# High and low halves of x1 in one tile: turning back per batch, channel mixing in column and row groups of the array

## The chip, the cores and the metric

The kernel runs on the 8 cores of one Trainium2 chip. Each core works on its own 16 of the 128 batches and exchanges nothing with the others. The metric is the device time of the slowest core, in microseconds. In the text PE is TensorE, DVE VectorE, ACT ScalarE, POOL GpSimd and SP SyncE.

## What is computed

The input x is (128, 64, 1024): batch, channel, time. Four steps follow, each added to its input:

```python
# L0: a long convolution per channel, masked by a length per batch (kernel = sum of 64 damped oscillations)
y = irfft(rfft(u_m, n=2*L) * rfft(kernel, n=2*L))[..., :L] + u_m * D[:, None]
x = x + y * mask[:, None, :]
# L1, L2: a rank-16 adapter per batch along the time axis (A, B gathered by two index vectors)
Bx = einsum('bni,bri->bnr', x, B[ids]);  x = x + einsum('bnr,bor->bno', Bx, A[ids])
# L3: a 64x64 channel matrix and a bias per batch, gathered by a third index vector
x = x + einsum('bct,bcd->bdt', x, weights[subjects]) + transpose(biases[subjects])
```

## The kernel before

**The convolutions.** x1 = x + L0(x) is made channel by channel with time on the partitions. The convolution is a product with a Toeplitz matrix that is loaded for each of the 64 channels from a table in DRAM into one half of the partitions of `toep` (SP's queue) and copied to the other half by DVE (`copy_rows`, line 687). PE (`convolve`, line 841) multiplies 24 times per channel: high x high, high x low and low x high of fp16 halves. Four channels make a chunk. The loop over 16 chunks (from line 753 on DVE, 501 on ACT, 404 on POOL) is written out by hand. For each chunk DVE keeps the masked result (`keep`, line 707), ACT writes the fp16 high part of x1 (`high_x1`, line 480) and DVE the low part (`low_x1`, line 712), into `x1h` and `x1l` of shape [time 128, 8, 16 batches, 64 channels]. POOL subtracts for the low part of x (`low_x`, line 351) and issues loads.

**Work beside the convolutions.** The same loops hold the preparation of the adapters, at chunks set by tables: B is turned on PE (line 852) and split into `bth` and `btl` (lines 462, 717), A is turned (860) and split (470, 722), the products of one layer's B with the other's A are made (`join`, 873) and written into the small matrices `mix` (`keep_mix`, line 736, four writes per four batches, at chunks 8, 10, 12 and 14). A itself is split into `a_hl` (476 on ACT, 728 on DVE): for a pair's batches 32 + 32 rows, 64 rows high in one half of the partitions and 64 rows low in the other, the halves changing places with the pair's number. The identity is added to the channel matrices (`add_identity`, line 696, two operations), and the result `iw`, block-diagonal per pair of batches ([128, 8 pairs, 128], cleared by POOL), is split into `iwh` (458) and `iwl` (413).

**The tail.** Once the last x1l is there, eight pairs of batches are mixed. For each pair:

- `down` (line 909): z = x1 times B, 24 products (8 time blocks, three products of halves) into one accumulation. DVE scales z on its way to SBUF (`scale_z`, 792).
- q (line 921): zf (64 columns) times iw, fp32. ACT copies it (532). m (line 925): mix times qf, fp32, 64 rows. ACT writes its high part qh (538), DVE its low part ql into the half of the partitions where A's low rows do not stand (800).
- `turn_back` (line 897): x1 back to channels on the partitions, 16 products with the identity (8 blocks, high then low added in PSUM). ACT writes the high part of the turned tile (527), DVE the low part (786). The turned tiles have two places in PSUM, used in turn.
- the mixing (939, 943, 944): per half of 512 times, iwh x high, iwh x low, iwl x high, qh x a_hl and ql x a_hl, each 128x128 weights by 512 columns, in one accumulation. ACT adds the bias to the lower half of the times (542), DVE to the upper (807), and SP stores 512 KB.

On PE the order of pair p is q(p), turn back(p+1), m(p), down(p+1), mixing(p). On ACT it is qf(p), high of turned(p+1), qh(p), output(p); on DVE ql(p), low of turned(p+1), scale z(p+1), output(p).

## Time and profile before

| | |
|---|---|
| median of 3 runs | 226.17 us (225.24 to 227.77) |
| the profiled execution | 225.69 us |
| its slowest core | span 223.9 us (the others 221.1 to 223.8) |
| PE busy | 134.8 us, 60% |
| DVE busy | 169.0 us, 75% |
| ACT busy | 70.7 us, 32% |
| POOL busy | 72.1 us, 32% |

"Busy" is the time in which at least one instruction of the engine ran. Columns of the arrays that are not used don't show in it, nor does the clock that was granted to PE. A line such as L841 is a line of the kernel.

### The profile page before, as it was taken

Reading aid. Unit: us, or ns where it says so; the run is one execution under the profiler, and the core shown is the slowest. Engines: PE = TensorE matmul, PEld = TensorE weight load, DVE = VectorE, ACT = ScalarE, POOL = GpSimd, SP = SyncE. Lnnn points to the kernel's source line nnn. Section 1 sums busy time; section 2 is a strip of 40 time slices with the busy share of each in tenths; the row PEclk is TensorE's granted clock in tenths of the full one; section 3 lists DMA queues with packets and bytes.
Section 4 is the critical chain, followed back from the end, with each engine's and each line's share of the span. In section 5 each row is a group of like instructions: output and inputs, shape, how many; then the busy total and the mean of one; then the engine's idle time right before and its main releaser. Section 6 shows DMA issues by size and latency. Waiting matters only on the chain.

```text
span 223.9 us, 5425 instructions; the slowest of 8 cores (221.1 to 223.9 us)
## 1 busy us (share of the span) xinstructions
PE 134.8 (60%) x2352; PEld 117.3 (52%) x2352; DVE 169.0 (75%) x275; ACT 70.7 (32%) x106; POOL 72.1 (32%) x65
## 2 busy tenths in 40 slices
PE   0000100631486519948694996857967399999982
PEld 0000000631486519948694996747966386556640
DVE  1899796999939993999499799699899824554441
ACT  2135053006401831254322224213331134334441
POOL 1578794665681096050063053080000000000000
PEclk9999999995558555996999599997999859999998
DMA  4996149725798635999999999997530001222233
GB/s 106 247 341 154 40 163 217 179 32 149 204 259 205 161 100 121 264 236 236 227 191 273 276 188 257 228 235 177 161 95 3 0 3 74 113 97 94 98 136 145
DMA packets 14010, 36.31 MB, mean 162 GB/s; under 512 B 5346, under 2 KB 5538, under 8 KB 13986
## 3 DMA queue, kind: packets, MB, share of 16 engines
q1 hardware_dynamic: 8850, 25.49, 44.6%
q0 software_dynamic: 2992, 10.23, 16.7%
q10 hardware_dynamic: 2144, 0.25, 0.9%
q8 instruction: 18, 0.29, 0.6%
q14 instruction: 6, 0.05, 0.1%
HBM read 31.47 MB, written 4.49 MB: 161 GB/s over the span
## 4 chain that ended last, share of the span: by engine, by line
DVE 51%; PE 30%; issue 8%; ACT 4%; POOL 2%; DMA 1%; ACTq 1%; SPq 0%; DVEq 0%
DVE toep L687 16%; PE ps L841 8%; DVE a_hl L728 5%; PE ps L939 5%; DVE xt L707 4%; PE ps L897 4%; PE ps L860 3%; PE ps L909 3%; DVE x1l L712 3%; DVE k_rounded L627 3%; DVE k_cu L650 2%; PE ps L944 2%; PE ps L925 2%; PE ps L943 2%; DVE work L574 1%
## 5 line engine op out<-in xcount | busy, mean ns | idle before, releaser
L841 PE MATMUL ps<-xh,toep 128*128 128x128 f16 (+7 forms) x1024 | 72.7, 211 | 28.0 <-DVE toep L687 25.2
L841 PEld LDWEIGHTS ps<-xh,toep 128*128 128x128 f16 x1024 | 68.3, 108 | 29.9 <-issue 15.2
L841 PE MATMUL ps<-xl,toep 128*128 128x128 f16 (+7 forms) x512 | 69.5, 211 | 0.1
L687 DVE COPY toep<-toep 64x2048 f16<-64x2048 f16 x64 | 52.5, 820 | 1.9
L841 PEld LDWEIGHTS ps<-xl,toep 128*128 128x128 f16 x512 | 51.8, 108 | 0.2 <-issue 0.2
L819 PE MATMUL ps<-k_v,k_u 128*32 128x32 f32 x128 | 2.6, 243 | 49.2 <-DVE k_v L656 49.2
L819 PEld LDWEIGHTS ps<-k_v,k_u 128*32 128x32 f32 x128 | 2.1, 153 | 49.4 <-issue 26.9
L480 ACT ACTIVATE x1h<-xt 128x512 f16<-128x512 f32 x16 | 10.0, 628 | 42.3 <-DVE xt L707 42.2
L707 DVE COPY_PREDICATED xt<-mask,ps 128x512 f32<-128x512 uint8 x16 | 11.8, 738 | 14.4 <-PE ps L841 14.1
L351 POOL TENSOR_TENSOR xl<-x_back,xh 128x1024 f16<-128x1024 f32 x8 | 17.2, 2145 | 1.2 <-ACT xh L432 1.1
L370 POOL DMA_DIRECT2D xt<-in_x x5 | 3.0, 608 | 42.0 <-DVE x1l L712 42.0
L728 DVE SCALAR_TENSOR_TENSOR a_hl<-work,a_hl 64x1024 f16<-64x1024 f32 x8 | 14.5, 1818 | 0.2
L712 DVE TENSOR_TENSOR x1l<-xt,x1h 128x512 f16<-128x512 f32 x16 | 12.0, 751 | 0.6
L800 DVE TENSOR_TENSOR ql<-ps,qh 64x128 f16<-64x128 f32 x8 | 2.3, 289 | 13.4 <-ACT qh L538 13.4
L786 DVE TENSOR_TENSOR toep<-ps,toep 128x1024 f16<-128x1024 f32 x8 | 9.7, 1215 | 2.6 <-ACT toep L527 2.5
L542 ACT ACTIVATE toep<-ps,wn 128x512 f32<-128x512 f32 x8 | 5.5, 687 | 17.4 <-PE ps L944 17.4
L527 ACT ACTIVATE toep<-ps 128x1024 f16<-128x1024 f32 x8 | 8.2, 1023 | 8.4 <-PE ps L897 8.4
L860 PE MATMUL ps<-const,work 128*128 128x64 f32 x64 | 9.2, 304 | 2.4 <-DVE btl L717 2.4
L432 ACT ACTIVATE xh<-x_back 128x1024 f16<-128x1024 f32 x8 | 8.4, 1046 | 7.2 <-DMA x_back<-in_x_back 6.1
L807 DVE TENSOR_SCALAR toep<-ps,wn 128x512 f32<-128x512 f32 x8 | 6.0, 750 | 5.6 <-PE ps L944 5.6
L860 PEld LDWEIGHTS ps<-const,work 128*128 128x128 f32 x64 | 8.7, 219 | 2.6 <-issue 2.6
L346 POOL TENSOR_TENSOR k_su<-k_su,par 128x640 f32<-128x640 f32 (+1 forms) x3 | 4.3, 1438 | 17.7 <-ACT k_cu L437 17.7
(134 smaller groups left out, 313.6 us busy)
## 6 DMA issues: line engine op xcount, KB each, us to landing
toep<-k_rows SPq DMA_DIRECT2D x64, 272.0 KB, 6.9
out<-toep SPq DMA_DIRECT2D x8, 512.0 KB, 2.7
x_back<-in_x_back POOLq DMA_DIRECT2D x6, 512.0 KB, 9.5
xt<-in_x POOLq DMA_DIRECT2D x5, 512.0 KB, 8.2
xt<-in_x SPq DMA_DIRECT2D x3, 512.0 KB, 9.7
x_back<-in_x_back SPq DMA_DIRECT2D x2, 512.0 KB, 6.8
const<-in_consts SPq DMA_DIRECT2D x1, 288.0 KB
mix<-in_consts SPq DMA_DIRECT2D x1, 256.0 KB
```

The costliest lines, as they stand in the source:

```text
L351: GP.tensor_tensor(m.xl[:, n % XHS, :, :], m.x_back[:, n % XBS, :, :], m.xh[:, n % XHS, :, :], ALU.subtract).then_inc(xl_ready, 1)
L432: S.activation(m.xh[:, n % XHS, :, :], m.x_back[:, n % XBS, :, :], ACT.Copy).then_inc(xh_ready, 1)
L480: S.activation(by_time(m.x1h, n), x_chunk(n), ACT.Copy).then_inc(x1h_ready, 1)
L687: V.tensor_copy(to, of).then_inc(table_copied, 1)
L707: V.copy_predicated(x_chunk(n), m.mask[:].rearrange("p j b h -> p (j b) h"), conv_bank(n).rearrange("p (h t) -> p t h", h=BANK_CH)).then_i ...
L712: V.tensor_tensor(by_time(m.x1l, n), x_chunk(n), by_time(m.x1h, n), ALU.subtract).then_inc(x1l_ready, 1)
L728: V.scalar_tensor_tensor(m.a_hl[others, p, :], m.a_s[rows, p // 2 % 2, :], A_SCALE, m.a_hl[rows, p, :], ALU.mult, ALU.subtract).then_inc(a ...
L786: V.tensor_tensor(m.xnl[:, p % 2, :], turned(p), m.xnh[:, p % 2, :], ALU.subtract).then_inc(xnl_ready, 1)
L841: last = PE.matmul(to[:, d * B:JB], m.toep[:, h % TS, cols, part], xs[:, slot, h % XC, 0:JB - d * B], start=(d == 0 and part == 0 and xs i ...
L860: last = PE.matmul(turned_a[:, j, :, :], m.a_s[:, k % 2, j * P:(j + 1) * P], const(m, "ident_a").rearrange("p (b l r) -> p b l r", b=4, l= ...
L897: last = PE.matmul(turned(p)[:, j * P:(j + 1) * P], xs[:, j, 2 * p:2 * p + 2, :].rearrange("p b h -> p (b h)"), m.ident[:], start=start, s ...
L939: PE.matmul(ps[:, 4 + half, :], w[:, p, :], xs[:, p % 2, cut], start=(i == 0), stop=False)
```

## The change

- `x1h` and `x1l` become one tile `x1` with the high and the low half of a batch side by side: [128, 8, 16, 2, 64]. `bth` and `btl` likewise become `bt`.
- `down` multiplies, per batch, the 128 columns high and low by the 64 columns high and low of B: 8 products per batch, 16 per pair. z is then 128 columns, all four combinations, copied as it is (`keep_z`).
- q is zf (128 columns) times `iw`, which now holds the channel matrix twice, in both halves of the partitions, per batch and not block-diagonal. DVE scales q and masks what belongs to the other batch (`scale_q`, in place of ACT's copy). `mix` has 128 rows, so its load and `keep_mix` are doubled.
- `turn_back` gives, per batch, one tile of 128 rows: 64 high and 64 low. There is no addition in PSUM and no split afterwards; ACT copies the first batch's (`keep_first`), DVE the second's (`keep_second`). Both batches fill the four banks, so there is one place for a pair, not two.
- the mixing: iwh (both halves of the rows) in column halves of the array, one for each batch, the terms with iwl and ql in quarters of 64 rows and 64 columns, the two row halves in different banks, and qh full. A's high rows now lie in the upper half of the partitions for every pair and the low rows in the lower. For every other pair ACT therefore writes the high part twice, the second time where DVE then subtracts it in place.
- on PE the order of pair p becomes down(p+1), m(p), turn back(p+1), mixing(p), q(p+1). On DVE: scale q(p), ql(p), z(p+1), second of turned(p+1), output(p). On ACT: qh(p), first of turned(p+1), output(p).

```diff
+    m.x1 = sb("x1", [P, J, B, 2, H], F16)
+    m.x1h, m.x1l = m.x1[:, :, :, 0, :], m.x1[:, :, :, 1, :]
...
+    m.bt = sb("bt", [P, J, B, 2, 2 * R], F16)
...
+    m.mix = sb("mix", [P, PAIRS, 2, 4 * R], F32)
...
+    m.iw = sb("iw", [P, B, H], F32)
+    m.iwh = sb("iwh", [P, B, H], F16)
+    m.iwl = sb("iwl", [H, B, H], F16)
+    m.zf = sb("zf", [P, P], F32)
+    m.qf = sb("qf", [P, P], F32)
...
+    m.xn = m.toep[:, 2:4, :, :].rearrange("p s t a -> p s (t a)")[:, :, 0:2 * L].rearrange("p s (b t) -> p s b t", b=2)
...
-                GP.memset(m.iw[:], 0.0).then_inc(iw_cleared, 1)
-                GP.memset(m.ql[:], 0.0).then_inc(ql_cleared, 1)
...
                 def high_a(p):
                     act.wait_ge(a_gathered[p // 2 % 2], 16 * (p // 4 + 1))
+                    own = own_rows(p)
+                    S.activation(m.a_hl[HALF:P, p, :], m.a_s[own, p // 2 % 2, :], ACT.Copy, scale=A_SCALE).then_inc(ah_ready, 1)
+                    if own.start == 0:
+                        S.activation(m.a_hl[own, p, :], m.a_s[own, p // 2 % 2, :], ACT.Copy, scale=A_SCALE).then_inc(ah_ready, 1)
...
-                for p in range(PAIRS):
-                    act.wait_ge(q_done, p + 1)
-                    S.activation(m.qf[:], ps_q, ACT.Copy).then_inc(qf_ready, 1)
-                    if p + 1 < PAIRS:
-                        high_turned(p + 1)
+                for p in range(PAIRS):
                     act.wait_ge(m_done, p + 1)
                     if p:
                         act.wait_ge(mixed_done, p)
                     S.activation(m.qh[:], ps_m, ACT.Copy).then_inc(qh_ready, 1)
+                    if p + 1 < PAIRS:
+                        keep_first(p + 1)
...
                     for b in range(2):
                         half = slice(H * b, H * (b + 1))
+                        for copy in range(2):
+                            V.tensor_tensor(pairs[H * copy:H * (copy + 1), :, b, :], m.wn[half, :, 0:H],
+                                            const(m, "eye2", half).unsqueeze(1).broadcast_to([H, PAIRS, H]), ALU.add).then_inc(identity_added, 1)
...
                         p, own = 2 * k + b // 2, 2 * R * (b % 2)
+                        for row in (2 * own, 2 * own + 2 * R):
+                            V.tensor_scalar(m.mix[row:row + R, p, :, own + R:own + 2 * R],
...
+                keep_z(0)
+                keep_second(0)
                 for p in range(PAIRS):
+                    scale_q(p)
                     dve.wait_ge(qh_ready, p + 1)
+                    V.tensor_tensor(m.ql[HALF:P], ps_m[HALF:P], m.qh[HALF:P], ALU.subtract).then_inc(ql_ready, 1)
                     if p + 1 < PAIRS:
+                        keep_z(p + 1)
+                        keep_second(p + 1)
                     dve.wait_ge(mixed_done, p + 1)
...
+                    for b in range(2):
+                        for j in range(J):
+                            last = PE.matmul(turned(b)[:, j * P:(j + 1) * P], m.x1[:, j, 2 * p + b, :, :].rearrange("p s h -> p (s h)"),
+                                             m.ident[:], start=True, stop=True)
...
+                    for b in range(2):
+                        for j in range(J):
+                            last = PE.matmul(ps[:, 6, 4 * R * b:4 * R * (b + 1)], m.x1[:, j, 2 * p + b, :, :].rearrange("p s h -> p (s h)"),
+                                             m.bt[:, j, 2 * p + b, :, :].rearrange("p s r -> p (s r)"), start=(j == 0), stop=(j == J - 1))
...
                     for half in range(2):
+                        for b in range(2):
+                            PE.matmul(ps[own[b], 4 + half, :], m.iwh[:, 2 * p + b, :], m.xn[:, p % 2, b, cuts[half]],
+                                      start=True, stop=False, skip_group_check=True)
                     pe.wait_ge(ql_ready, p + 1)
+
+                    def low_terms(half, stop):
+                        for b in range(2):
+                            PE.matmul(ps[own[b], 4 + half, :], m.iwl[:, 2 * p + b, :], m.xn[0:H, p % 2, b, cuts[half]],
+                                      start=False, stop=stop, skip_group_check=True)
+                            last = PE.matmul(ps[own[b], 5 - half, :], m.ql[HALF:P, own[b]], m.a_hl[HALF:P, p, cuts[1 - half]],
+                                             start=False, stop=stop, skip_group_check=True)
+                        return last
+
+                    low_terms(0, False).then_inc(first_lows_added, 1)
                     for half in range(2):
+                        PE.matmul(ps[:, 4 + half, :], m.qh[:], m.a_hl[:, p, cuts[half]], start=False, stop=False, skip_group_check=True)
+                    pe.wait_ge(first_lows_added, p + 1)
+                    last = low_terms(1, True)
                     last.then_inc(mixed_done, 1)
+                    if p + 1 < PAIRS:
+                        mix_q(p + 1)
```

## Rows read from the trace of the kernel before

**Rows 1.** The page, the chain that ended last, shares of the span by engine

```profile
DVE 51%; PE 30%; issue 8%; ACT 4%; POOL 2%; DMA 1%; ACTq 1%; SPq 0%; DVEq 0%
```

**Rows 2.** The chain in order of time, tail: start us, us, what

```profile
178.53 1.46 PE ps L909 x24
...
187.96 1.00 PE ps L897 x16
188.96 0.42 PE ps L925 x2
...
216.67 0.27 ACT qf L532
...
216.98 0.48 PE ps L925 x2
```

**Rows 3.** Cut into stretches: us, busy PE, PEld, DVE, ACT, POOL, granted clock, DMA

```profile
178.50:187.40 8.90, 8.87 (x94) 6.79 (x94) 3.00 (x5) 2.37 (x4) 0.00 (x0) 0.68 0.01 2
...
196.90:215.90 19.00, 19.00 (x217) 11.91 (x216) 9.39 (x16) 8.14 (x16) 0.00 (x0) 1.00 0.27 112
```

**Rows 4.** Timeline of PE, one pair: start us, us, what

```profile
196.70 0.38 PE L944 MATMUL ps<-a_hl,ql 128*128 128x512 f16 x1
197.01 0.43 PE L921 MATMUL ps<-iw,zf 128*64 128x128 f32 x2
197.38 0.23 PE L897 MATMUL ps<-ident,x1h 128*128 128x128 f16 x1
...
198.79 0.20 PE L909 MATMUL ps<-bth,x1h 128*128 128x64 f16 x1
...
199.50 0.60 PE L939 MATMUL ps<-toep,iwh 128*128 128x512 f16 x2
...
201.44 0.38 PE L944 MATMUL ps<-a_hl,ql 128*128 128x512 f16 x1
```

**Rows 5.** Groups by shape: busy us, mean ns of one, idle before

```profile
L786 DVE TENSOR_TENSOR toep<-ps,toep 128x1024 f16<-128x1024 f32 x8 | 9.7, 1215 | 2.6 <-ACT toep L527 2.5
...
L819 PE MATMUL ps<-k_v,k_u 128*32 128x32 f32 x128 | 2.6, 243 | 49.2 <-DVE k_v L656 49.2
```

**Rows 6.** Timeline of PE at 41 us and at 92 us

```profile
41.07 0.66 PE L819 MATMUL ps<-k_v,k_u 128*32 128x32 f32 x32 [13.45 <-DVE k_v L656]
...
41.95 0.31 PE L841 MATMUL ps<-xl,toep 128*128 128x128 f16 x1
42.06 0.41 PE L841 MATMUL ps<-xh,toep 128*128 128x128 f16 x2
...
92.13 0.17 PE L841 MATMUL ps<-xh,toep 128*128 128x16 f16 x1
92.16 2.03 PE L852 MATMUL ps<-const,b_s 128*128 128x128 f32 x16
```

**Rows 7.** Timeline of DVE in the tail

```profile
201.86 0.75 DVE L807 TENSOR_SCALAR toep<-ps,wn 128x512 f32<-128x512 f32 x1 [0.48 <-PE ps L944]
...
217.81 0.29 DVE L800 TENSOR_TENSOR ql<-ps,qh 64x128 f16<-64x128 f32 x1 [0.98 <-ACT qh L538]
```

**Rows 8.** Timeline of ACT, DVE and POOL beside the convolutions

```profile
93.76 1.06 ACT L476 ACTIVATE a_hl<-work 64x1024 f16<-64x1024 f32 x1 [4.08 <-issue]
...
123.44 1.41 DVE L696 TENSOR_TENSOR iw<-wn,const 64x512 f32<-64x512 f32 x2
...
126.99 0.73 DVE L707 COPY_PREDICATED xt<-mask,ps 128x512 f32<-128x512 uint8 x1 [1.42 <-PE ps L841]
...
131.12 0.83 DVE L736 TENSOR_SCALAR mix<-ps 16x32 f32<-16x32 f32 x4
...
132.81 2.15 POOL L351 TENSOR_TENSOR xl<-x_back,xh 128x1024 f16<-128x1024 f32 x1
...
133.47 3.49 DVE L687 COPY toep<-toep 64x2048 f16<-64x2048 f16 x3
...
146.81 4.83 DVE L728 SCALAR_TENSOR_TENSOR a_hl<-work,a_hl 64x1024 f16<-64x1024 f32 x1
```

## What I expect

> **What bounds the kernel now.** I read the page first. The chain that ended last [rows 1] is DVE for half of the span and PE for under a third, so I split the span. Up to 178.5 us the 64 convolutions run, and DVE (the copies of line 687, and whatever is queued among them) is seldom idle; behind that lies the tail, in which eight pairs of batches are mixed. The chain of the tail [rows 2] is PE from the first product (line 909, at 178.53) to the last: one pair's second product (line 925) starts at 188.96, the last pair's at 216.98. The cut into stretches [rows 3] shows PE busy without a gap from 196.9 to 215.9 at the full clock, DVE half of that time, ACT less. A pair takes 4.74 us: line 944 ends one at 196.70 and the next at 201.44 [rows 4]. So a pair costs what PE does in it, and anything that takes PE work away is gain until DVE or a wait comes up behind it.
>
> The pair before, in starts [rows 4]: q (line 921) 0.37, turning back (16 products of 128 columns) 1.00 [rows 2], m 0.42 [rows 2], down (24 products of 64 columns, 0.03 apart) 0.71, ten products of 512 columns at 0.215 each = 2.15, small rests beside them.
>
> **What the tail gains on PE.** Down goes from 24 products to 16: 0.24 off. Turning back stays 16 products of 128 columns. The ten 512-column products become 2 full ones, 4 in column halves (128x64) and 8 in quarters (64x64). If halves run in twos and quarters in fours, that is 2 + 2 + 2 = 6 passes, 1.29 us for 2.15.
>
> Do they run beside each other? Line 819 is the one place where the kernel already uses column groups: 32 products of 32 fp32 columns, each in the column group of its block, take 0.66 us in all, 0.24 of which is the last one's own duration, so they start (0.66 - 0.24) / 31 = 13.5 ns apart [rows 5, 6]. Just behind it a product of 128 columns takes 0.107 us (41.95 to 42.06 [rows 6], the 1.2 GHz level), so 32 columns one after the other need 27 ns at least. Column groups therefore do overlap, moving operands from different tiles included. Row groups (two row halves at once, into two PSUM banks) stand in no row; their cost is 0 to one more pass for each of the two quarter sets: 0 to 0.43 a pair. I take 0, as the groups in the other direction overlap.
>
> **What the tiling costs.** A 512-column product starts at 196.70, its columns are through at 196.915, and q starts only at 197.01: 0.095 of nothing [rows 4]. q fills 64 columns of the array. Where the tiling stays 128x128 there is no such rest, though the type changes: a 16-column fp16 product at 92.13 is followed by an fp32 one at 92.16 [rows 6]. So a change of tiling costs about 0.095. Before there are four in a pair (into and out of q, into and out of m, which has 64 rows). After, q and m are both 128x128 and these four go, while five come: into halves, into quarters, out of them, into quarters, out again at q. Beyond that comes the weight load, which nothing hides behind such a rest: q takes 0.37 from its start to the next line's; 0.095 of that is the rest at its end and 2 x 0.107 its two fp32 products of 128 columns (two clocks a column), which leaves 0.06. I take 0.15 for each of the three steps into a smaller tiling and 0.10 for the step back to the full array ahead of the qh products: 0.55 a pair within the mixing. From below: 0.10 in all, if the array fills one tile while another drains; from above 0.8, twice 0.095 for each of the four.
>
> The Trainium skill (TensorEngine Tiling (Array Packing), Key Properties) says that a change of tiling mode, not of the tile alone, drains TensorE. The trace agrees, with 0.095 us. By that page's speedups alone (twice for a dimension of 64) a pair would take 0.55 us less than by its drain. The same page's Restrictions say that column tiling switches Fast Weight Load off, which would show as weight loads that are no longer hidden; in the trace a weight load of 64 columns shows 0.06 (q, above), and the sum has 0.05 a step for it.
>
> **What comes up behind PE.** The new PE work of a pair is q 0.32, down 0.47, m 0.32 (0.42 less its step), turning 0.90 (1.00 less its step), mixing 1.29 + 0.55, a step 0.10: 3.95. But a ring closes first. DVE now scales q (line 921's result), and in its queue that stands behind the upper half of the output of the pair before; m waits for it. The ring: m 0.32, turning back 0.90, mixing 1.84, then 0.20 from the last column (201.44 + 0.215) to DVE's start (201.86) [rows 7], output half 0.75 [rows 7], scaling 0.29 (128 columns, as ql at 217.81 [rows 7]), 0.04 to PE (ACT's qf ends at 216.94, m starts at 216.98 [rows 2]). Sum 4.34 us. PE waits about 0.4 of it. The other work of DVE in the ring fits: ql and z end 0.5 us after turning back has ended, and the copy of the second batch (1.22, as line 786 [rows 5]) starts then and ends about when the mixing does. ACT loses qf and has time over.
>
> So 6 rings from the second m to the last take 26.0 instead of 216.98 - 188.96 = 28.0 [rows 2]: 2.0 off. The start: before, 10.4 us from 178.53 to the second m, most of it at the slow clock (granted 0.68 up to 187.4 [rows 3]). After: down 16 x 0.053 = 0.86, turning 1.70, 0.35 to DVE less a column pass, whose copy of the second batch (1.22) now stands ahead of the scaling (0.29): m at 4.35; m 0.5, turning 1.3 (the clock rises within it, as it rose about 5.7 after the start before), mixing 1.84, and 1.28 to the next m: 9.3, 1.1 off. The last pair: before, 6.9 from its m to the end. After, m to ql's input is 0.83 as now, and the first 512-column products have to wait for qh too, which eats what six passes save: 0 off. The tail together: **3.1 us off**.
>
> **What the convolutions pay.** All of this is DVE work queued among the copies that feed PE.
> - The mix tables: four bursts of 4 small writes become 8, 0.21 each (0.83 for four [rows 8]). The third and the fourth burst (162 and 174 us) lie in a stretch where DVE has no gap: 0.83 each, in full. The second (146) stands ahead of a DVE operation that sits blocked until GpSimd's subtractions are over (4.83 for 1.22 [rows 8]): 0. The first is odd. GpSimd's subtraction starts at 132.81 and lasts 2.15 [rows 8]; a copy that comes into it takes until its end (the three at 133.47 take 3.49 for 2.13 [rows 8]). With 8 writes the copy right behind them starts at 131.12 + 2 x 0.83 + 0.03 = 132.81, the same moment. If it gets in first, GpSimd waits for it and the later copies come out 0.7 late; if not, it comes out when the subtraction ends and everything behind it 1.5 late. I take 1.1.
> - Adding the identity: 2 to 4 operations, 1.41 more [rows 8]; behind it DVE waits 1.42 for PE at 126.99 [rows 8]. That cover just hides it: 0, and 1.4 if it is gone.
> - ACT writes the high part of A twice for every other pair, 1.05 more. The one at 93.76 delays the next table, but the DVE operation behind that one (the low part of A) then stands blocked behind a GpSimd subtraction, as the one at 146.81 does [rows 8]: 0, from above 0.95. The other three lie where ACT, busy a third of the span, only waits for DVE.
> - Fewer memsets on GpSimd (1.3 us), a larger table load on SP's queue (256 KB more, in a stretch with idle DMA), other strides at the same size: 0.
>
> Together **2.8 us on**, from 2.4 to 5.1.
>
> **The sum.** 3.1 off, 2.8 on: 0.3 off. The profiled execution took 225.69, 0.5 under the median of 226.17, so 225.4 on its own scale and 225.9 on the median's; I say 225.5, nearer the first, whose rows I used. About 1% (2.3 us) is what a measurement of this kernel can tell from no change.
>
> **Rivals.**
> - *Likeliest, 0.47:* as summed. Its own range, with 0.35 to 0.7 for the tiling steps of a pair and 2.4 to 3.6 for the convolutions: 224.0 to 227.5.
> - *The steps cost little, 0.26:* the array refills under the drain, 0.10 to 0.3 a pair, and the first burst loses only 0.7. Eight times 0.35 is 2.8 off more: 222.3. For it: the 32-column products start 7 to 14 ns apart with their loads. Against it: each of the old steps shows its 0.095 [rows 4].
> - *Row groups do not overlap, 0.14:* each quarter set takes two passes; 0.43 x 8 = 3.4 on: 228.9, slower. It decides from 0.37 a pair on (228.4). No row speaks for or against it. The Trainium skill (same page, Gotcha 1: PSUM Pressure) says that row tiles cannot use one PSUM bank at once; the new code gives the two row halves different banks, so the rule is kept.
> - *DVE's covers fall, 0.08:* the identity's 1.4 and ACT's 0.95 come through: 227.9, the upper edge of within 1%.
> - *The clock, 0.05:* PE now rests 0.4 in each ring and 0.1 at each step. If the granted clock fell to the lower level, the 512-column passes alone would cost 1.3 more a pair: 235 and over. Against it: between 196.9 and 215.9 PE had its four rests a pair and the clock stayed at 1.00 [rows 3].
>
> Faster by over 1%: the second case and a little of the first, 0.30. Slower by over 1%: the third, the fifth, and parts of the fourth and first, 0.26. Within: 0.44. The range reaches to the second case and to the third: 222.3 to 228.9.
>
> **What the new profile would show.** The starts of the quarter products of a set: within 0.05 us of each other if row groups overlap, 0.2 apart in twos if not. The time between two m products: 4.3 if the ring is right, under 4.0 if steps are cheap, 4.7 and over in the third case; what ends PE's wait ahead of m: DVE's scaling. The first product of the tail (178.53 now): 181.3 if the convolutions pay 2.8, and the length of the copy behind the first mix burst tells who got in first. The DVE wait of 1.42 at 126.99 should be gone. A tail that starts no later, or a clock under 1.00 in its middle, would make the prediction wrong.

## The result: 1.2% slower, and the profile after

The kernel after takes 228.81 us (median of 19 runs, 227.07 to 229.58), the kernel before 226.53 (19 runs beside them): ratio 1.0118, 95% interval [1.0092, 1.0144]. The ratio leaves out four runs of the kernel before that lay over 1.5% above its fastest one. I had said 225.5 us, within 1% of before and slightly faster. The time lies in my range, at its upper edge; the sign is wrong.

Page of the kernel after, slowest core:

```profile
span 227.0 us, 5393 instructions; the slowest of 8 cores (223.7 to 227.0 us)
...
PE 129.9 (57%) x2320; PEld 114.7 (51%) x2320; DVE 178.7 (79%) x301; ACT 74.9 (33%) x102; POOL 71.0 (31%) x63
...
DVE 54%; PE 27%; issue 9%; ACT 4%; DMA 1%; ACTq 1%; POOL 1%; SPq 0%; DVEq 0%
```

PE lost 5 us of busy time and DVE gained nearly 10. In [rows 1] DVE had 51% of the chain and PE 30%; now it is 54 and 27.

**Where it went.** For each chunk I took the start of `keep` (DVE, L707 before, L705 after) as the median over the eight cores, and for the tail its first product. The right column is what had been added by then:

| point | before, us | after, us | added by then |
|---|---|---|---|
| chunk 0 | 54.65 | 55.47 | 0.82 |
| chunk 2 | 75.50 | 76.33 | 0.83 |
| chunk 3 | 87.50 | 90.49 | 2.99 |
| chunk 7 | 115.62 | 118.43 | 2.81 |
| chunk 8 | 125.62 | 129.54 | 3.92 |
| chunk 10 | 140.61 | 146.26 | 5.65 |
| chunk 12 | 156.89 | 162.56 | 5.67 |
| chunk 13 | 163.85 | 170.40 | 6.55 |
| chunk 15 | 175.21 | 182.69 | 7.48 |
| first product of the tail | 177.38 | 184.87 | 7.49 |

So the convolutions pay 7.5, not 2.8, in these two executions. The tail itself takes 41.3 us (median) for 45.2: 4.0 off, not 3.1.

**The tail.** Timeline of PE in the kernel after, one pair:

```profile
206.09 0.40 PE L957 MATMUL ps<-toep,iwl 64*64 64x512 f16 x1
206.09 0.40 PE L959 MATMUL ps<-a_hl,ql 64*64 64x512 f16 x1
206.10 0.40 PE L957 MATMUL ps<-toep,iwl 64*64 64x512 f16 x1
206.10 0.40 PE L959 MATMUL ps<-a_hl,ql 64*64 64x512 f16 x1
206.43 0.49 PE L923 MATMUL ps<-iw,zf 128*128 128x128 f32 x2
206.76 0.63 PE L914 MATMUL ps<-bt,x 128*128 128x64 f16 x16
207.56 0.49 PE L935 MATMUL ps<-qf,mix 128*128 128x128 f32 x2 [0.17 <-DVE qf L797]
207.88 1.06 PE L902 MATMUL ps<-ident,x 128*128 128x128 f16 x16
208.87 0.62 PE L951 MATMUL ps<-toep,iwh 128*64 128x512 f16 x4
209.42 0.40 PE L957 MATMUL ps<-toep,iwl 64*64 64x512 f16 x1
...
209.76 0.60 PE L965 MATMUL ps<-a_hl,qh 128*128 128x512 f16 x2
210.30 0.40 PE L957 MATMUL ps<-toep,iwl 64*64 64x512 f16 x1
...
210.64 0.49 PE L923 MATMUL ps<-iw,zf 128*128 128x128 f32 x2
```

Timeline of DVE over the same pair:

```profile
206.56 0.75 DVE L811 TENSOR_SCALAR toep<-ps,wn 128x512 f32<-128x512 f32 x1 [0.56 <-PE ps L959]
207.22 0.28 DVE L797 TENSOR_TENSOR qf<-ps,const 128x128 f32<-128x128 f32 x1
...
208.98 1.23 DVE L787 CAST toep<-ps 128x1024 f16<-128x1024 f32 x1
210.76 0.75 DVE L811 TENSOR_SCALAR toep<-ps,wn 128x512 f32<-128x512 f32 x1 [0.56 <-PE ps L959]
```

Four quarter products start within 0.01 us, and 0.34 after the first of them the next tiling begins (206.09 to 206.43): one pass of 0.215 and a step. Column and row groups overlap in full. From the last column of turning back (about 208.77, since its 0.99 ends in a step) to the last column of the mixing (210.30 + 0.215) it is 1.75, so 0.46 for four steps; I had 1.29 + 0.55 = 1.84. From one pair's m to the next it is 4.21 us, on all cores, for 4.68 before; what ends PE's wait is DVE's scaling, behind the output half, as forecast (4.34).

Cut into stretches, same core: us, busy PE, PEld, DVE, ACT, POOL, granted clock, DMA:

```profile
185.70:194.90 9.20, 8.88 (x100) 7.07 (x100) 4.48 (x8) 3.01 (x4) 0.00 (x0) 0.68 0.01 2
194.90:219.90 25.00, 23.75 (x284) 14.46 (x284) 16.13 (x30) 11.94 (x18) 0.00 (x0) 1.00 0.31 127
```

The clock is as in [rows 3]: 0.68 at the start, 1.00 from there on, rests of PE or not. When it rises differs by core: 5.4 to 6.0 us after the first product on most, 3.2 to 3.9 on the others, in both kernels. The start of the tail is about 1 us shorter on the latter: 9.3 for 10.3 to the second m before, 8.1 to 8.5 for 9.2 after. So medians of single executions scatter: the tail of the kernel before takes 45.2 here and 44.6 in the ninth run.

**The convolutions.** Timeline of DVE in the kernel after at chunk 3, core 3, then POOL in the same stretch:

```profile
82.46 0.82 DVE L651 TENSOR_TENSOR k_u<-k_cu,k_eu 128x640 f32<-128x640 f32 x1
83.21 3.09 DVE L653 TENSOR_TENSOR k_v<-k_tv,k_ev 128x640 f32<-128x640 f32 x1
86.33 0.69 DVE L684 COPY toep<-toep 64x2048 f16<-64x2048 f16 x1
```

```profile
83.47 2.13 POOL L350 TENSOR_TENSOR xl<-x_back,xh 128x1024 f16<-128x1024 f32 x1
```

DVE's last product of the table takes 3.09 us instead of 0.82, until POOL's subtraction is over; the Toeplitz copy behind it and all of chunk 3 wait. That is the 2.2 at chunk 3. Seven cores pay it (on core 7, where k_u is held up, the increment is 15.90); core 2 does not (12.27 us from chunk 2 to chunk 3, for 12.0 before). And at the first mix burst, core 7, DVE and then POOL:

```profile
126.64 2.84 DVE L694 TENSOR_TENSOR iw<-wn,const 64x512 f32<-64x512 f32 x4
...
133.78 0.68 DVE L720 TENSOR_TENSOR atl<-ps,ath 128x512 f16<-128x512 f32 x1
134.38 1.70 DVE L735 TENSOR_SCALAR mix<-ps 16x32 f32<-16x32 f32 x8
136.11 2.58 DVE L684 COPY toep<-toep 64x2048 f16<-64x2048 f16 x1
138.73 0.74 DVE L705 COPY_PREDICATED xt<-mask,ps 128x512 f32<-128x512 uint8 x1
```

```profile
135.98 2.15 POOL L350 TENSOR_TENSOR xl<-x_back,xh 128x1024 f16<-128x1024 f32 x1
```

POOL got in 0.13 ahead of the copy, which takes 2.58 for 0.69. So it is on all eight cores (ahead by 0.09 to 0.14, the copy 2.6).

### The profile page after: what moved, and what is told of

It is laid out like the page before. It is cut to its first block, busy times and chain, and to the rows that moved or that the text cites. A ratio compares the mean times of both kernels' runs of the same rounds, so it can differ in the third digit from the quotient of the medians.

```text
span 227.0 us, 5393 instructions; the slowest of 8 cores (223.7 to 227.0 us)
## 1 busy us (share of the span) xinstructions
PE 129.9 (57%) x2320; PEld 114.7 (51%) x2320; DVE 178.7 (79%) x301; ACT 74.9 (33%) x102; POOL 71.0 (31%) x63
## 4 chain that ended last, share of the span: by engine, by line
DVE 54%; PE 27%; issue 9%; ACT 4%; DMA 1%; ACTq 1%; POOL 1%; SPq 0%; DVEq 0%
DVE toep L684 15%; PE ps L845 10%; DVE a_hl L726 4%; PE ps L902 4%; DVE xt L705 4%; DVE x L710 3%; DVE k_rounded L624 3%; DVE toep L811 3%; PE ps L957 2%; DVE mix L735 2%; DVE k_cu L647 2%; PE ps L951 2%; PE ps L965 2%; PE ps L935 2%; PE ps L877 2%
## 5 line engine op out<-in xcount | busy, mean ns | idle before, releaser
L684 DVE COPY toep<-toep 64x2048 f16<-64x2048 f16 x64 | 55.6, 869 | 2.0
L479 ACT ACTIVATE x<-xt 128x512 f16<-128x512 f32 x16 | 10.0, 628 | 47.7 <-DVE xt L705 47.6
L705 DVE COPY_PREDICATED xt<-mask,ps 128x512 f32<-128x512 uint8 x16 | 11.8, 737 | 12.1 <-PE ps L845 11.8
L726 DVE SCALAR_TENSOR_TENSOR a_hl<-work,a_hl 64x1024 f16<-64x1024 f32 x8 | 12.5, 1557 | 0.2
L710 DVE TENSOR_TENSOR x<-xt,x 128x512 f16<-128x512 f32 x16 | 11.1, 692 | 0.6
L787 DVE CAST toep<-ps 128x1024 f16<-128x1024 f32 x8 | 9.8, 1226 | 1.8 <-PE ps L902 1.8
L473 ACT ACTIVATE a_hl<-work 64x1024 f16<-64x1024 f32 x8 | 8.4, 1055 | 5.2 <-issue 5.0
L902 PE MATMUL ps<-ident,x 128*128 128x128 f16 x128 | 9.7, 237 | 0.0
L864 PE MATMUL ps<-const,work 128*128 128x64 f32 x64 | 8.5, 288 | 1.6 <-DVE bt L715 1.6
L902 PEld LDWEIGHTS ps<-ident,x 128*128 128x128 f16 x128 | 9.0, 108 | 0.1
```

Source lines behind the costliest of these rows:

```text
L479: S.activation(by_time(m.x1h, n), x_chunk(n), ACT.Copy).then_inc(x1h_ready, 1)
L684: V.tensor_copy(to, of).then_inc(table_copied, 1)
L705: V.copy_predicated(x_chunk(n), m.mask[:].rearrange("p j b h -> p (j b) h"), conv_bank(n).rearrange("p (h t) -> p t h", h=BANK_CH)).then_i ...
L710: V.tensor_tensor(by_time(m.x1l, n), x_chunk(n), by_time(m.x1h, n), ALU.subtract).then_inc(x1l_ready, 1)
L726: V.scalar_tensor_tensor(m.a_hl[0:HALF, p, :], m.a_s[own, p // 2 % 2, :], A_SCALE, m.a_hl[own, p, :], ALU.mult, ALU.subtract).then_inc(al_ ...
L787: V.tensor_copy(m.xn[:, p % 2, 1, :], turned(1)).then_inc(xn1_ready, 1)
```

## The experiments

Each ratio is to runs of the kernel before made beside it. The increment into a chunk is the time from the start of the preceding chunk's `keep` to its own; where no core is named it is the median over the eight cores of one profiled execution.

**1. The wider table and the larger load, on the kernel before.**

```diff
-           ("z_scale", 4 * R), ("mix", 4 * R), ...
+           ("z_scale", 4 * R), ("spare", 4 * R), ("mix", 4 * R), ...
...
-    m.mix = sb("mix", [4 * R, PAIRS, 2, 4 * R], F32)
+    m.mix = sb("mix", [P, PAIRS, 2, 4 * R], F32)
```

> The kernel before with only the larger tables: the constant table gets 64 more columns (rows of 749 instead of 685 numbers) and the mix table is loaded into 128 rows instead of 64; nothing reads the added parts. In the changed kernel the first masked result (chunk 0) came 0.8 us later and the one of chunk 3 3.0 us later than before, ahead of any added DVE work. Theory A (the larger loads delay the first small table load, on which DVE's first index computation waits, and the shift of all of DVE against GpSimd then makes copies fall into GpSimd's subtractions): chunk 0 later by 0.8, chunk 3 by 1 to 3, the whole run 0.8 to 3 us slower than before. Rival B (the loads are hidden, the loss comes from the missing memsets of GpSimd or from chance): chunk 0 and the run as before, within 0.3 us.

Measured: ratio 1.0038 [0.9996, 1.0079]; chunk 0 at 55.46 (+0.81), increment into chunk 3 11.99, first product of the tail +1.07. So the 0.8 ahead of chunk 0 comes with the tables, and the 2.2 at chunk 3 does not: that half of theory A failed. The interval of the ratio still holds 1.

**2. The memset of `iw` put back, on the kernel after.**

```diff
+                GP.memset(m.iw[:], 0.0).then_inc(iw_cleared, 1)
                 GP.memset(m.ath[:], 0.0)...
```

> The changed kernel with GpSimd's clearing of iw put back at its old place (0.95 us, needed for nothing but its time). Theory A (the 2.2 us lost between chunks 2 and 3 come from where DVE's operations fall against GpSimd's, and the missing memset moved them): 1 to 2 us faster than the changed kernel, which was 2.7 over the kernel before, so 0.7 to 1.7 us over before. Rival B (only the early shift matters, or GpSimd's own lateness is the bound): as the changed kernel or up to 1 us slower.

Measured: the increment into chunk 3 (14.18 in after) is 12.0 to 12.3 again on seven cores, the first product of the tail comes at 183.15 for 184.87, and the median span falls from 225.8 to 224.0. But the eighth core had 16.04, and the time is 229.3, ratio 1.0162 [1.0092, 1.0233]. On that core the order was upset earlier, DVE being late itself (core 4, DVE, then POOL):

```profile
77.27 5.95 DVE L685 COPY toep<-toep 64x2048 f16<-64x2048 f16 x3
...
84.72 2.96 DVE L652 TENSOR_TENSOR k_u<-k_cu,k_eu 128x640 f32<-128x640 f32 x1
```

```profile
79.20 1.71 POOL L346 TENSOR_TENSOR k_cu<-k_cu,par 128x640 f32<-128x640 f32 x1
...
84.85 2.13 POOL L350 TENSOR_TENSOR xl<-x_back,xh 128x1024 f16<-128x1024 f32 x1
```

The memset was a spacer between two operations that hold each other up when they meet: on most cores it is enough. The metric is the slowest core, and one of eight suffices: in all four executions the slowest stands 1.3 to 2.7 us over the next. So the memset gives its time back on most cores, and the kernel is no faster for it.

**3. The doubled DVE work left out.** The identity is added in two operations over all 128 partitions, so each half of `iw` holds the matrix of one batch and not of both, and a mix burst writes four times, so the second copy of its rows is missing. The output is not the reference's.

```diff
-                        for copy in range(2):
-                            V.tensor_tensor(pairs[H * copy:H * (copy + 1), :, b, :], ...
+                        V.tensor_tensor(pairs[:, :, b, :], m.wn[:, :, 0:H], ...
-                        for row in (2 * own, 2 * own + 2 * R):
+                        for row in (2 * own,):
```

> The changed kernel without the doubled DVE work: the identity is added in two operations over all 128 partitions instead of four over 64 (each half of iw then holds one batch's matrix, not both, so the output is not the reference's), and each mix burst writes 4 times, not 8 (the second copy of the mix rows is left out). Theory A (the added DVE work queued among the copies costs 0.87 in each of the last two bursts, about 2 at the first, 0 to 1 at the identity): 3.5 to 4.8 us faster than the changed kernel, so 0.8 to 2.1 us faster than the kernel before. Rival B (the loss beside the convolutions comes mostly from the other parts): 1.7 us faster than the changed kernel, which is the last two bursts alone, so still 1 us slower than before.

Measured: 0.9886 [0.9818, 0.9955]; first product of the tail at 179.52, 5.35 us earlier than in after. By increments (after / here): chunk 8 11.11 / 10.07, chunk 9 8.51 / 5.60, chunk 10 8.26 / 9.19, chunks 13 and 15 7.84 / 6.97 and 6.53 / 5.66. From chunk 7 to the tail that is 4.2 us, by the medians of the starts. By increments the parts are: identity about 1, first burst 2.91 - 0.93 = 1.98, third and fourth 0.87 each; they add up to 0.5 more, as medians need not add up. The remaining 1.1 arose ahead of chunk 7, where the two kernels do the same.

**4. The doubled work done by ACT.** DVE writes one half, ACT copies it to the other; nothing is left out.

```diff
+                    for b in range(2):
+                        S.activation(pairs[H * (1 - b):H * (2 - b), :, b, :], pairs[H * b:H * (b + 1), :, b, :], ACT.Copy)
...
+                        S.activation(m.mix[row:row + R, p, ...], m.mix[2 * own:2 * own + R, p, ...], ACT.Copy)
```

> The changed kernel with the doubled work given to ACT: DVE adds the identity twice and writes each mix burst 4 times, as in the kernel before, and ACT, which is busy a third of the time, copies the second rows from SBUF. The output is complete. Theory A: as the run without the doubled work, within 0.7 us, so 0.3 to 2.1 us faster than the kernel before. Rival B (ACT's copies, 12 to 16 small ones and two of 64x512, get onto the path through the high parts of x1 and the turned B): 1 to 2 us less gained than in the run without the doubled work.

Measured: 0.9923 [0.9892, 0.9954]; first product of the tail at 179.61, increments 9.99, 5.60, 9.18, 6.97, 5.66 as in the third. The burst is short again, and the copies behind it meet the subtraction as they did in [rows 8] (core 7, DVE, then POOL). `keep`, which reads PSUM, is not held up beside it:

```profile
131.75 0.83 DVE L750 TENSOR_SCALAR mix<-ps 16x32 f32<-16x32 f32 x4
...
133.21 0.74 DVE L720 COPY_PREDICATED xt<-mask,ps 128x512 f32<-128x512 uint8 x1
133.97 3.54 DVE L700 COPY toep<-toep 64x2048 f16<-64x2048 f16 x3
```

```profile
133.35 2.16 POOL L351 TENSOR_TENSOR xl<-x_back,xh 128x1024 f16<-128x1024 f32 x1
```

The change as such is faster than before by 0.8% once its extra writes leave DVE.

**5. POOL waits for the table before its memsets**, on top of the fourth, so that its subtraction cannot meet DVE's products.

```diff
+                gp.wait_ge(tables_ready, 8)
                 GP.memset(m.ath[:], 0.0)...
```

> The run with the doubled work on ACT, and in it GpSimd waits, ahead of its two memsets and its fourth subtraction, until DVE has made the last tables of the convolution kernels. Theory A (without the memset of iw that subtraction starts in the same moment as DVE's last table product, at about 7.1 us behind chunk 2, and the product then takes 2.9 to 3.1 us for 0.8): that product takes 0.8 on every core, chunk 3 follows chunk 2 by 12.0 us or less for 14.1 to 15.9, the run 1.5 to 3 us faster than with the doubled work on ACT alone. Rival B (the delay only moves to the next wait, since GpSimd's later work comes later): within 0.7 us of it.

Measured: the increment into chunk 3 is 11.7 to 12.0 on every core (14.18 in the fourth), so what made DVE's product long was POOL's subtraction. But chunk 5 costs 9.69 for 8.86 and chunk 6 9.01 for 7.59, and the ratio is 0.9958 [0.9927, 0.9989], no better than the fourth's. At chunk 6 DVE waits for PE, 3.46 us for 1.87 on core 3. PE stands still there in the middle of a channel, where no wait of the program is (core 3, PE):

```profile
108.17 0.19 PE L861 MATMUL ps<-xl,toep 128*128 128x64 f16 x1
110.98 0.25 PE L861 MATMUL ps<-xh,toep 128*128 128x64 f16 x2 [2.62 <-issue]
```

Stops of this kind stand in all fourteen traces, before and after included, and always ahead of the same products: the 347th, 728th, 855th, 1235th and 1362nd above all (chunks 2, 5, 6, 10 and 11), which lie about 127 or a multiple of it apart. Each such stop over 0.5 us ends 1.2 to 1.8 us after a packet of 16 KB on the instruction queue has landed. So PE has come to code that is not loaded yet. In the fifth run the stops ahead of the 728th and the 855th take 1.5 to 3.8 us and 0.4 to 2.7 us, on all eight cores; in the fourth there is one, of 0.78 us on one core. What the early DVE gained at chunk 3 was spent waiting for code. Why the code landed later here than in the kernel before, where the stop ahead of the 728th is at most 0.5 us, stays open.

**6. The ring opened**: q(p+1) is scaled ahead of the output half of pair p, on the kernel after.

```diff
+                scale_q(0)
                 for p in range(PAIRS):
-                    scale_q(p)
...
+                        scale_q(p + 1)
                     dve.wait_ge(mixed_done, p + 1)
```

> The changed kernel, but DVE scales q of the next pair ahead of the output half of the pair before. Theory A (the tail's 4.21 us a pair are a ring through DVE: m, turning back, mixing, output half, scaling): the output half (0.67 from its start to the scaling's) leaves the ring and q's product (0.1 step and 0.32) and 0.2 of latency enter it, so about 4.0 a pair, 0.2 to 0.3 less, 1.5 to 2 us over the tail. Rival B (PE alone sets the pace, its wait ahead of m is only apparent): 4.21 as in the changed kernel. Beside the convolutions nothing changes.

Measured: m follows m after 3.95 us instead of 4.21, on all cores; the tail takes 38.7 (median) for 41.3; ratio 1.0052 [1.0017, 1.0087], where after has 1.0118. Seven rings of 0.26 are 1.8 of these 2.6 us; most of the rest is the start, at which the clock rose earlier on five cores here and on two in after.

**7. The table back at 685 columns**, on top of the fourth.

```diff
-           ("ident_b", P), ("ident_a", P))
+           ("ident_b", P), ("ident_a", 4 * R))
...
```

> The run with the doubled work on ACT, with the constant table back at 685 numbers a row (the second identity matrix stored as the 64 columns that are read). The mix table's load stays at 128 rows. In the run of the kernel before with only the larger tables, chunk 0 came 0.81 us later. Theory A (the table's longer rows or its larger second load delay the small first load, on which DVE's first index computation waits): chunk 0 at 54.65 as before, 0.8 us earlier, and the run 0.8 faster than with the doubled work on ACT alone. Rival B (the mix table's load of 512 KB is the cause): chunk 0 stays at 55.4.

Measured: chunk 0 at 55.81, not earlier; 0.9921 [0.9890, 0.9953], as the fourth. The first theory, that the number of columns in a row is what matters, fell.

**8. Fourth to seventh together.** No new edit, but that `scale_q(0)` stands ahead of the first `keep_second`.

> All four together: doubled work on ACT, GpSimd waiting for the last tables, scaling of q ahead of the output half (and, for the first pair, ahead of the copy of the turned tile), table rows at 685 numbers. The output is complete. Theory A (the four are independent parts of the time): the sum of their gains, 4 to 6 us faster than the kernel before, 220 to 222 us. Rival B (a gain ahead moves DVE against GpSimd so that other operations collide): 2 us or more of the sum is missing.

Measured: 222.56 us, 0.9852 [0.9810, 0.9893]: faster than both kernels, 1.5% under before, but 0.6 us over the top of what I expected. The tail takes 38.6. PE stands for code as in the fifth run, up to 3.5 us.

**9. The kernel before once more**, for its first loads.

> The kernel before, once more, with a profile. Disputed: the 0.8 us by which chunk 0 comes later (54.65 us in the trace of before as median over the cores, 55.4 to 55.8 in every trace with the changed tables). Theory A: the larger loads make it late: then this run's chunk 0 is again at 54.6 to 54.8 and VectorE's first idx operation starts at 4.2 us. Rival B: the first trace was an execution in which the first loads landed early, and the kernels do not differ: then chunk 0 is here at 55.4 to 55.8 and the idx operation at 5.0 to 5.3. The increment into chunk 3 stays at 12.0 by both.

Measured: 226.13 us, chunk 0 at 54.64, the first idx operation at 4.26 us (median; 3.72 to 5.47 over the cores). So the early chunk 0 was no accident of one trace. Into chunk 3 all cores take 12.0 to 12.3. Here is the space that the memsets kept (core 3, DVE, then POOL):

```profile
82.62 0.82 DVE L656 TENSOR_TENSOR k_v<-k_tv,k_ev 128x640 f32<-128x640 f32 x1
```

```profile
80.93 0.94 POOL L400 MEMSET iw<- 128x1024 f32 x1
...
83.60 0.85 POOL L403 MEMSET ql<- 128x256 f16 x1
84.41 0.58 POOL L370 DMA_DIRECT2D xt<-in_x  x1
85.01 2.15 POOL L351 TENSOR_TENSOR xl<-x_back,xh 128x1024 f16<-128x1024 f32 x1
```

**10. The mixing matrix over 128 rows alone**, on the kernel before.

```diff
-    consts[0:4 * R, COL["mix"]].unsqueeze(1).broadcast_to([4 * R, 2 * PAIRS, 4 * R])
+    consts[:, COL["mix"]].unsqueeze(1).broadcast_to([P, 2 * PAIRS, 4 * R])
```

> The kernel before with only the mixing matrix loaded over 128 rows (512 KB for 256 KB), tables at their width of 685 columns. Theory A: this load, which the run with the table back at 685 columns kept, is what delays the small table load: chunk 0 at 55.4 to 55.8 us, idx at 5.0 to 5.3. Against it speaks that its issue is at 6.5 us, after the wait has ended. Rival B: neither load matters: chunk 0 stands where the unchanged kernel has it on this chip.

Measured: idx at 4.23, chunk 0 at 54.64: this load costs nothing there. The one run took 229.21 us all the same (225.46 to 228.38 in seven runs of before beside it): two cores had 15.97 and 16.43 into chunk 3, though here POOL has all its memsets. On the slower one DVE's three copies had already met POOL's earlier products, DVE came to k_u at 85.69, and POOL's subtraction started at 85.82 (core 4):

```profile
77.49 6.70 DVE L687 COPY toep<-toep 64x2048 f16<-64x2048 f16 x3
...
85.69 2.96 DVE L654 TENSOR_TENSOR k_u<-k_cu,k_eu 128x640 f32<-128x640 f32 x1
```

So the memsets are no sure protection either. Whether the larger load has a part in this, one run does not show.

**11. The table 64 columns wider alone**, on the kernel before.

```diff
-           ("z_scale", 4 * R), ("mix", 4 * R), ...
+           ("z_scale", 4 * R), ("spare", 4 * R), ("mix", 4 * R), ...
```

> The kernel before with only the table 64 columns wider (749 for 685), the mixing matrix loaded over 64 rows. Theory A (the load of the matrix is the cause): chunk 0 at 54.6 to 54.8 us. Rival B (the longer table is enough): 55.4 to 55.8 us. Rival C (neither matters): as the unchanged kernel on this chip.

Measured: one run, 227.88 us; idx at 5.33 us (5.17 to 5.53), chunk 0 at 55.73, tail begun 1.3 later than in the ninth. The same operation on core 0, here, and then in the ninth (idle before it in brackets):

```profile
5.50 0.36 DVE L669 TENSOR_SCALAR idx<-idf,const 128x4 int32<-128x4 f32 x2 [2.10 <-DMA const<-in_consts]
```

```profile
4.27 0.36 DVE L669 TENSOR_SCALAR idx<-idf,const 128x4 int32<-128x4 f32 x2 [0.87 <-DMA const<-in_consts]
```

So adding columns is enough. The seventh had 685 columns and was late too (5.38), so width alone is not the rule; it also differs from before in what stands where in the table and in SBUF. What makes the first small load land 0.9 later stays open.

**12. Fourth and sixth together**, without the wait and the narrower table (`scale_q(0)` stands as in the eighth).

> The kernel after with the doubled mix and identity written by ScalarE instead of VectorE, and the scaling of q(p+1) ahead of the output half: the two changes that each gained alone, without the wait on GpSimd and without the narrower table that the last version also had. If they add up: 0.992 of before by the first and a further 1.9 us in the tail by the second, so 0.984 (222.4 us), increment into chunk 3 at 14.2 us again, period in the tail 3.96 us. Rival: the wait on GpSimd had gained something on the slowest core: then this one is above 0.987.

Measured: 0.9855 [0.9770, 0.9941], increment into chunk 3 14.1, m after m 3.95. The two gains add up, and the two edits left out bring nothing that shows, though four runs and this interval would not show 0.5%. One pair (core 1), PE without a rest:

```profile
199.99 0.49 PE L952 MATMUL ps<-qf,mix 128*128 128x128 f32 x2
200.31 1.06 PE L918 MATMUL ps<-ident,x 128*128 128x128 f16 x16
201.30 0.62 PE L968 MATMUL ps<-toep,iwh 128*64 128x512 f16 x4
...
203.07 0.49 PE L940 MATMUL ps<-iw,zf 128*128 128x128 f32 x2
203.39 0.63 PE L931 MATMUL ps<-bt,x 128*128 128x64 f16 x16
203.94 0.49 PE L952 MATMUL ps<-qf,mix 128*128 128x128 f32 x2
```

m 0.32, turning back 0.99, mixing with the step to q 1.77, q 0.32, down 0.55: 3.95. The prediction's sum of the PE work was 3.95 too, with 0.08 too much for steps and 0.08 too little for down.

## Why the prediction was wrong

**The step that failed** is the last one under what the convolutions pay, "Fewer memsets on GpSimd (1.3 us), a larger table load on SP's queue ...: 0". It measured 2.2 at chunk 3 and 0.8 ahead of chunk 0, 3.0 of the 4.7 us by which the convolutions cost more than the 2.8 (they also lie outside the 2.4 to 5.1 that I had given for them). I had asked what POOL saves, not what POOL starts sooner. The ninth run's rows show what was to be asked: k_v ends at 83.44, the subtraction starts at 85.01. Without 0.94 and up to 0.85 of memsets nothing is left between them. That the two engines hold each other up I had read in [rows 8] and used at 132.81, but only where DVE got new work. The second run shows what the missing memset is worth: with it back the tail begins 1.7 us earlier in the median. The fifth takes the same loss away in another way and gains nothing, as PE then stands for its code. The tenth and eleventh runs show that on the kernel before columns in the table, not the matrix's load, delay the first small load; the seventh shows that in the new kernel the width is not the whole cause. No row that I had read of before tells of it.

**The first mix burst**: 1.1 taken between 0.7 and 1.5; it cost 1.7 (table above) to 2.0 (third run). POOL got in first, the dearer of my two cases. Up to the low part of chunk 9 its price is right: from the burst's first write 5.87 us before and 7.28 after on core 7, 1.41 more. The rest, 0.5 on that core, is a longer wait for PE ahead of chunk 10 (2.85 us for 2.28). The upper bound of 5.1 for the convolutions had this term at 1.1 and not at 1.5.

**The identity**: 0 was taken and 1.4 if the cover is gone. It cost 1.1 (table) or about 1.0 (third run), but 0.4 by the median increments of the two kernels. DVE now has no wait there and the increment into chunk 8 is 11.11 on every core; before it spread from 9.9 to 11.3. The cover of 1.42 that I read on core 6 is there on four cores (waits of 1.22 to 1.46): their increments were 11.0 to 11.3, and the work costs nothing, as forecast. Three cores had no wait (9.86) and pay 1.25, and one had 0.61 (10.43) and pays 0.7. The step that failed is that one core's cover stood for all.

**Third and fourth burst**: 0.83 each forecast, 0.88 each measured, and 0.87 given back in the third and fourth runs. The second: 0 forecast, 0.1 measured and gone by chunk 12. Right.

**ACT's second copy of A**: 0, from above 0.95. DVE waited 2.46 for ACT at 102.91 (core 7), for 0.61 before, and the increment into chunk 5 grew by 0.9. The cover that I had named gave back its 1.0 (the low part of A behind it takes 1.21 for 2.21), but the wait had grown by 1.85. Chunk 6 gave it back, and between chunks 3 and 7 after lost nothing (-0.2), but by something else: before, PE stood 1.0 to 2.3 us for its code ahead of the 855th product on five of eight cores, after, being later, on one. The 0 came out by luck. No run leaves the second copy out, so its own price is not shown.

**The tail**: 3.1 off forecast, 4.0 measured. The start is 1.1 off (first product to second m 9.2 for 10.3 on the cores whose clock rises late), as forecast; the last pair 0 (6.83 for 6.9). The six rings are 6 x (4.68 - 4.21) = 2.8 off, not 2.0. The ring was the right one; in it, the mixing with its steps took 1.75 and not 1.84, and the scaling started 0.66 behind the output half's start and not 0.75 (0.04 of that came back as a later start of the output half). A step costs 0.095 into a smaller tiling (the second halves start at 209.11, the quarters at 209.42) and 0.125 back to the full array (quarters at 209.42, qh at 209.76); I had 0.15 and 0.10, so the 0.05 for an uncovered weight load into the smaller ones was not there. The Trainium skill (TensorEngine Tiling (Array Packing), Key Properties) has a change of mode drain TensorE; the runs agree, at about 0.1 us each.

**The rivals.** Row groups overlap: that one is out. Its number, 228.9, is nearest to the measured 228.81, but by accident, as the trace has nothing of its mechanism. The steps were cheap, but the ring had closed before they could pay: opened (sixth and twelfth runs) it gives the 3.95 of the sum. "DVE's covers fall" (227.9, chance 0.08) is nearest in kind: both covers that it names failed, in part, but most of the loss came by the term that no rival had. The clock in the middle of the tail did not move. In the sum: 7.5 - 4.0 = 3.5 us on, in medians over the cores of one execution each, against 2.8 - 3.1 = 0.3 off. The slowest cores of the two executions are 3.1 apart, and by the ratio over all runs it is 2.7.

## What to carry to other kernels

Removing work from an engine that nobody waits for is an edit like any other: say what it starts sooner, and whether that meets an operation which cannot run beside it. Where one of two engines holds the other up, the order in which two operations arrive is worth more than their lengths, and the margin between them should be read on all cores, since the slowest sets the time. Work that a packing of the array doubles (here writes into both halves of the partitions) belongs on an engine with time to spare: that alone turned +1.2% into -0.8%, and one reordering in the ring that the change closes made it -1.5%. A cover read on one core is a cover on that core only. And a gain ahead of a place where PE stands for its code can be spent there.

## What the runs showed of the hardware

- Four products of 64x64 weights and 512 fp16 columns, two row halves by two column halves, start within 0.01 us, and the next tiling begins 0.34 us after: a pass of 0.215 and a step. By estimate that is a fourth of four such passes one after the other, which no run has.
- Going from one tiling to another costs about 0.095 us into a smaller one and 0.125 back; no uncovered weight load shows ahead of the smaller tiles.
- A subtraction of 128x1024 on POOL (2.13 to 2.16 us) and an SBUF-to-SBUF operation on DVE do not run together. The DVE operation then takes up to 3.09 us for 0.82 and 2.58 for 0.69. It happened also where DVE's record starts 0.13 to 0.26 us ahead of POOL's (85.69 against 85.82; 83.21 against 83.47). `keep`, which reads PSUM, takes its usual 0.74 beside the subtraction (fourth run, 133.21 against 133.35).
- With sixty-four more columns in the constant table of the kernel before, DVE's first operation on its first 54.5 KB starts about 1 us later (5.33 for 4.26, medians over eight cores of one execution each). Why stays open.
- PE can stand for its own code: always ahead of the same products, about 127 or a multiple of it apart, up to 3.8 us (fifth run), until 1.2 to 1.8 us after a 16 KB packet of the instruction queue has landed. Ahead of the 728th and the 855th product the stops are there where PE comes early (first and fifth run: on all cores) and missing where it comes late (third, sixth and twelfth: on none).
